# Token and weight transposes in fp16, and a new order of all four engines' calls, in an mLSTM and quantised-FFN block

## The chip, the cores and the metric

The kernel runs on the 8 cores of one Trainium2 chip. Each core does 8 of the 64 sequences by itself; nothing is exchanged. The time is the device time of the slowest core in microseconds (us). Engines: PE is TensorE (matmuls; PEld its weight loads), DVE is VectorE, ACT is ScalarE, POOL is GpSimd, SP issues the DMAs. The engines run side by side, each through its own list of instructions in order, and wait for each other by semaphores.

## The reference

Per sequence of 128 tokens with 256 features:

```python
q = layernorm(x); k = v = ctx
ig, fg = gates([q, k, v])                       # 8 heads each
cs = cumsum(log_sigmoid(fg))
D = exp(cs[s] - cs[t] + ig[t] - rowmax)         # lower triangle
C = (q_h @ k_h.T / sqrt(32)) * D
h = C / (max(|C.sum(-1)|, exp(-rowmax)) + 1e-6) @ v_h
x = x + layernorm(h) * ln_scale

def bit_linear(x, w):                           # 8 bit rows, ternary weights
    xq = round(x * 127 / max|x|) * max|x| / 127
    wq = clip(round(w / mean|w|), -1, 1) * mean|w|
    return xq @ wq.T
y = bit_linear(layernorm(x), w1)                # 256 -> 1024
y = silu(depthwise_conv1d(y, taps of 3) + b)
x = x + bit_linear(y, w2)                       # 1024 -> 256
```

## The kernel before

A core holds all its 8 sequences in SBUF and runs them through three stages that overlap. All four compute engines have a list of some 45 to 197 calls, written out by hand; a call such as `weigh(i, c)` holds its semaphore waits and one to eight instructions. The list is the order: a call whose wait is not over holds everything behind it on its engine.

**Front (0 to 28 us).** x, ctx, w1 and w2 come in over SP's queue. DVE normalises x (`norm_x(i)`), PE transposes pairs of sequences (`turn_qk(u)`, u = 0 to 7; `UNIT` says that 0, 1, 4, 5 are of ctx and 2, 3, 6, 7 of x), ACT copies them out of PSUM (`copy_qk(u)`) and spreads q over the heads (`spread_heads(i)`, four instructions). PE makes the gates of four sequences in four calls (`gate(0)` to `gate(3)`, then 4 to 7). From them ACT takes `log_sigmoid(g)`, DVE the running sums and maxima (`gate_min`, `gate_sums`, `gate_max`, `gate_parts`, `floor_logs`, `spread_parts`) that become the exponents. `fill_keys`, `fill_rows` and `clear_heads` set constants.

**Cell (28 to 68 us), per sequence i and half c of the heads.** PE: `exponents(i, c)`, `score(i, c)`, `values(i)`. ACT: `decays(i, c)`, an exp of what `exponents` left in PSUM. DVE: `weigh(i, c)` multiplies scores and decay, then `row_sum`, `normaliser`, `inverse`, `cell_rows`, `cell_stats`, `cell_moments`, `weigh_cell`. POOL: `finish_cell`. In between the weights are made ready: ACT sums |w| (`sum_weights(k)`), PE adds it up (`total_weights`), DVE makes the scale (`weight_factors`), ACT rounds (`round_weights(w)`, by adding a large constant, `MAGIC`), DVE clips to three levels (`cut_weights(w)`), PE transposes (`turn_weights(w, k)`, eight calls of four transposes), ACT copies out of PSUM and subtracts the constant (`copy_weights`). The rows of x go through `norm_mid`, `quantise_mid`, `dequantise_mid`, `high` and `low` (an fp16 pair), `turn_ffn_in` (four fp16 transposes) and `copy_xt`.

**FFN (65 to 113 us).** The eight sequences go as 4, 2 and 2 (index q), the hidden features as 8 chunks c. PE `hidden(q, c)`; ACT `middle_tap`, `right_part`; DVE `left_tap`, `right_tap`; POOL `add_right` (the convolution). PE `turn_hidden(i, half)`, ACT `silu(i, half)`, DVE `token_max` and `token_scale(p)` (the last instructions of it are a reciprocal and the output's factor), POOL `quantise(n)` (multiplies and adds `MAGIC`), PE `turn_back(n, half)` (16 calls of four transposes), ACT `round_back(n, half)`, PE `ffn_out(n)`, DVE `finish(n)`, and SP stores.

`turn_weights` and `turn_back` transpose fp32 numbers of the form MAGIC + integer with `ident_f`; the copies behind them take MAGIC away again.

Of the kernel before, what the change touches and what calls it, by code (L numbers as in the profile page):

```python
# [12 lines left out]
ALU = mybir.AluOpType  # L13
ACT = mybir.ActivationFunctionType
# [9 lines left out]
MASKED = -1e30  # L24
LN_EPS = 1e-5
# [16 lines left out]
def build_program(nc, x, ctx_in, igate_w, igate_b, fgate_w, fgate_b, ln_scale, w1, conv_w, conv_b, w2, out):  # L42
# [29 lines left out]
    with ExitStack() as stack:  # L72
# [273 lines left out]
        def _(pe):  # L346
# [72 lines left out]
            def turn_weights(w, k):  # L419
# [131 lines left out]
            def turn_back(n, half):  # L551
# [40 lines left out]
            turn_qk(3)  # L592
            turn_qk(4)
            gate(2)
            turn_qk(5)
            gate(3)
            turn_qk(6)
            score(0, 0)
            score(0, 1)
            gate(4)  # L600
# [5 lines left out]
            turn_floor(0)  # L606
            gate(7)
            exponents(1, 0)
            exponents(1, 1)
            values(0)  # L610
            score(1, 0)
            score(1, 1)
            exponents(2, 0)
            exponents(2, 1)
            score(2, 0)
            score(2, 1)
            exponents(3, 0)
            values(1)
            exponents(3, 1)
            score(3, 0)  # L620
            score(3, 1)
            values(2)
            exponents(4, 0)
            exponents(4, 1)
            total_weights()
            values(3)
            exponents(5, 0)
            exponents(5, 1)
# [64 lines left out]
            turn_back(0, 0)  # L693
            hidden(2, 1)
            turn_back(0, 1)
            turn_hidden(5, 0)
            turn_back(1, 0)
            turn_back(1, 1)
            hidden(2, 2)
# [19 lines left out]
            ffn_out(3)
# [13 lines left out]
        def _(act):  # L733
# [86 lines left out]
            def round_weights(w):  # L820

                act.wait_ge(w_factor, 1)
                act.activation(w_raw[:, w, :], w_raw[:, w, :], ACT.Copy, bias=MAGIC,
                               scale=w_scale[:, w:w + 1]).then_inc(w_rounded[w], 1)

            def copy_weights(w, k):
# [3 lines left out]
                src = turn_bank[j % 2][:]  # L830
# [6 lines left out]
                act.activation(to, src, ACT.Copy, bias=-MAGIC).then_inc(w_ev, 1)  # L837
# [59 lines left out]
            def round_back(n, half):  # L897
# [788 lines left out]
```

## Time and profile before

| | |
|---|---|
| median of 2 runs | 116.71 us (116.5 to 116.93) |
| the profiled execution | 116.29 us |
| its span, slowest core | 114.5 us (the 8 cores: 113.3 to 114.5) |
| busy in the span | PE 101.1 us, 88%; DVE 90.2, 79%; ACT 95.7, 84%; POOL 54.3, 47%; PE weight loads 74.7, 65% |
| granted TensorE clock | 1.0 of full on six cores, 0.997 on two |
| transposes in question | L430 32 of weights, L564 64 of tokens (L508 is the fp16 `turn_ffn_in`) |
| DMA | 5.62 MB; busy in the first 20 us and, a little, in the last 14 |

The span runs from the first to the last instruction; the device time holds some 1.8 us around it. Matmuls on PE overlap, so PE's busy time and the mean length of one matmul say less than the distance between starts. In a row of the timeline or the groups, "idle before" is the time that the engine waited ahead of it, and the arrow names what released it.

### The profile page before, as it was taken

The page shows a single profiled execution, that of the slowest core. Times are in us where ns is not written, and L with a number is a line of the kernel's source. Part 1 is how long each engine was busy: PE and PEld are TensorE (multiplying, and loading weights), DVE is VectorE, ACT ScalarE, POOL GpSimd, SP SyncE. Part 2 cuts the span into 40 slices and gives each one's busy share as a digit, 9 for nine tenths or more (in the row PEclk, how much of TensorE's full clock was granted, in tenths as well). Part 3 has the DMA queues.
Part 4 walks back from the last instruction along what each step waited for, and adds up shares of the span by engine and source line. Part 5 has one row for each costly group of instructions (what it writes and reads, how often), then busy time and mean ns, then how long its engine had stood idle before and what let it go on. Part 6 is the DMA issues. An engine that isn't in the chain of part 4 may idle for free.

```text
span 114.5 us, 2141 instructions; the slowest of 8 cores (113.3 to 114.5 us)
## 1 busy us (share of the span) xinstructions
PE 101.1 (88%) x687; PEld 74.7 (65%) x693; DVE 90.2 (79%) x242; ACT 95.7 (84%) x185; POOL 54.3 (47%) x97
## 2 busy tenths in 40 slices
PE   0994989986999999999999999898878899998990
PEld 0993966744837687458967466266556687997880
DVE  1505943863999988998999899999999999988141
ACT  0995299999999998984999998799999999996540
POOL 7833950000000776976987613566144938440600
PEclk9999999999999999999999999999999999999999
DMA  1889999000000000000000000000000000011213
GB/s 15 209 153 315 328 296 221 3 4 3 3 1 3 4 7 0 0 3 0 0 0 6 0 3 0 0 0 0 6 0 0 0 3 0 0 45 52 92 50 139
DMA packets 7187, 5.62 MB, mean 49 GB/s; under 512 B 2680, under 2 KB 6904, under 8 KB 7176
## 3 DMA queue, kind: packets, MB, share of 16 engines
q1 hardware_dynamic: 7072, 5.43, 17.4%
q10 hardware_dynamic: 104, 0.05, 0.5%
q8 instruction: 6, 0.10, 0.4%
q14 instruction: 5, 0.04, 0.1%
HBM read 4.39 MB, written 1.05 MB: 48 GB/s over the span
## 4 chain that ended last, share of the span: by engine, by line
PE 34%; DVE 32%; ACT 14%; DMA 8%; issue 5%; POOL 4%; SPq 0%; DVEq 0%; ACTq 0%; POOLq 0%
DMA ctx_rows<-in_ctx 8%; ACT q_heads L793 7%; PE score L479 6%; PE bank L493 6%; DVE hid L1423 6%; PE bank L564 5%; DVE hid L1430 3%; PE bank L581 3%; ACT qk L760 3%; DVE mx L1437 3%; DVE cmat L1315 3%; DVE xn L1412 2%; PE hidden L527 2%; PE bank L403 2%; DVE mx L1396 2%
## 5 line engine op out<-in xcount | busy, mean ns | idle before, releaser
L1103 POOL TENSOR_SCALAR ve<-mv 128x1 f32<-128x1 f32 (+2 forms) x14 | 3.1, 218 | 29.0 <-DVE mv L1359 23.4
L493 PEld LDWEIGHTS bank<-vals,cmat 128*128 128x128 f32 x128 | 15.3, 192 | 1.3 <-issue 0.5
L479 PE MATMUL score<-q_heads,qk 128*128 128x512 f32 x32 | 15.6, 603 | 0.0
L493 PE MATMUL bank<-vals,cmat 128*128 128x33 f32 x128 | 15.2, 273 | 0.0
L793 ACT ACTIVATE q_heads<-qk 32x256 f32<-32x256 f32 x32 | 13.2, 412 | 0.4
L527 PE MATMUL hidden<-xt,w1t 128*128 128x256 f16 (+1 forms) x64 | 11.5, 312 | 1.8 <-DVE hid L1430 1.1
L1158 POOL TENSOR_SCALAR tok<-tok,q 128x1024 f32<-128x1024 f32 x8 | 8.9, 1125 | 8.4 <-DVE q L1448 8.4
L1315 DVE SCALAR_TENSOR_TENSOR cmat<-score,decay 128x512 f32<-128x512 f32 x16 | 10.8, 683 | 2.1 <-ACT decay L844 1.8
L1104 POOL TENSOR_TENSOR rs<-ve,half_neg 128x1 f32<-128x1 f32 (+2 forms) x14 | 11.7, 835 | 1.2
L1153 POOL TENSOR_TENSOR hid<-hid,right 128x254 f32<-128x254 f32 (+1 forms) x9 | 7.2, 805 | 9.9 <-DVE hid L1423 9.9
L903 ACT ACTIVATE hq<-bank 128x512 f16<-128x512 f32 x16 | 9.3, 611 | 3.1 <-PE bank L564 3.0
L527 PEld LDWEIGHTS hidden<-xt,w1t 128*128 128x128 f16 x64 | 5.6, 97 | 7.3 <-DVE hid L1423 2.7
L877 ACT ACTIVATE hid<-hidden,conv_bias,tap 128x256 f32<-128x256 f32 (+1 forms) x16 | 10.0, 651 | 0.4 <-PE hidden L527 0.2
L1437 DVE TENSOR_REDUCE mx<-tok 128x2 f32<-128x1024 f32 x8 | 9.7, 1213 | 0.5 <-ACT tok L894 0.5
L564 PE MATMUL bank<-ident_f,tok 128*128 128x128 f32 x64 | 9.0, 274 | 0.4 <-ACT hq L903 0.3
L1423 DVE SCALAR_TENSOR_TENSOR hid<-hidden,tap,hid 128x254 f32<-128x254 f32 (+1 forms) x16 | 9.1, 572 | 0.0
L479 PEld LDWEIGHTS score<-q_heads,qk 128*128 128x128 f32 x32 | 5.4, 190 | 4.4 <-issue 4.0
L351 PE MATMUL bank<-ident_f 128*128 128x128 f32 x28 | 5.4, 380 | 3.0 <-POOL ident_h L1079 3.0
L564 PEld LDWEIGHTS bank<-ident_f,tok 128*128 128x128 f32 x64 | 7.2, 141 | 1.1 <-issue 0.7
L351 PEld LDWEIGHTS bank<-ident_f 128*128 128x128 f32 x28 | 5.2, 292 | 3.0 <-POOL ident_h L1079 3.0
L1143 POOL TENSOR_TENSOR halves<-xn,halves 128x256 f16<-128x256 f32 x8 | 5.8, 734 | 2.0 <-ACT halves L860 1.9
L581 PE MATMUL bank<-w2t,hq 128*128 128x256 f16 x48 | 6.1, 272 | 0.1
(154 smaller groups left out, 256.8 us busy)
## 6 DMA issues: line engine op xcount, KB each, us to landing
x_in<-in_x SPq DMA_DIRECT2D x2, 512.0 KB, 8.8
ctx_rows<-in_ctx SPq DMA_DIRECT2D x2, 512.0 KB, 9.8
hid<-in_w SPq DMA_DIRECT2D x1, 1024.0 KB, 14.6
hid<-in_w SPq DMA_DIRECT2D x2, 512.0 KB, 12.1
out<-mid SPq DMA_DIRECT2D x2, 256.0 KB, 2.1
out<-mid SPq DMA_DIRECT2D x4, 128.0 KB, 2.3
keys<-parts SPq DMA_DIRECT2D x18, 2.0 KB
ln_row<-in_ln_scale SPq DMA_DIRECT2D x1, 128.0 KB, 8.9
```

The costliest lines, as they stand in the source:

```text
L351: pe.matmul(to, ident_f[:], ident_f[:], start=True, stop=True)
L479: pe.matmul(b_score[:, c, :], qk[:, i, KC + c, :], q_heads[:, i % RING, c].rearrange("p r s -> p (r s)"), start=True, stop=True).then_inc( ...
L493: mm = pe.matmul(b_cell[:, CELL * h:CELL * (h + 1)], cmat[:, i % 2, h // HALF, h % HALF, :], vals[:, i, h, :], start=True, stop=True)
L527: mm = pe.matmul(chunk_bank(q, c), w1t[:, k % KC, c * P:(c + 1) * P], xt[:, g, k, at], start=k == 0, stop=k == 2 * KC - 1)
L564: mm = pe.transpose(back_bank[half][:, k * P:(k + 1) * P], tok[:, n % SEQS, c * P:(c + 1) * P], ident_f[:])
L581: mm = pe.matmul(out_bank[n], hq[:, c, i * S:(i + 1) * S], w2t[:, c, :], start=c == 0 and not second, stop=c == HC - 1 and not first)
L793: ins = act.activation(q_heads[rows, i % RING, :, r, :], qk[rows, i, 0:KC, :], ACT.Copy)
L877: act.activation(chunk(q, c), chunk_bank(q, c), ACT.Identity, bias=conv_bias[:, c:c + 1], scale=tap[:, c, 1:2]).then_inc(mid_tap, 1)
L1104: return pool.tensor_tensor(rs[:, lo:lo + n], ve[:, lo:lo + n], half_neg[:, 0:n], ALU.pow)
L1315: dve.scalar_tensor_tensor(out=cmat[:, i % 2, c], in0=b_score[:, c, :].rearrange("p (r s) -> p r s", r=HALF), scalar=DH ** -0.5, in1=decay ...
L1423: dve.scalar_tensor_tensor(out=t[:, :, 1:], in0=h[:, :, :S - 1], scalar=tap[:, c, 0:1], in1=t[:, :, 1:], op0=ALU.mult, op1=ALU.add).then_i ...
L1437: dve.tensor_reduce(mx4[:, g, at:at + 2, half], tok[:, at:at + 2, half * HID // 2:(half + 1) * HID // 2], AX.X, ALU.max, apply_absolute_va ...
```

## The change

Rows and weights are quantised with another constant: `HALF_MAGIC = MAGIC + 0x6600`. An fp32 number near 1.5 x 2^23 has a step of one, so MAGIC + 0x6600 + q, q an integer of at most 128 in size, holds in its lower 16 bits the bit pattern of the fp16 number 1536 + q. `low_half` views every second 16-bit element, and `turn_weights` and `turn_back` transpose this view with the fp16 identity into an fp16 view of the same PSUM bank: the count of transposes and their shapes stay, the type changes, and the load reads two bytes out of every four. The copies behind them read fp16 and subtract 1536.

```diff
+HALF_ONE = 1536.0
+HALF_MAGIC = MAGIC + 0x6600
...
+        def low_half(ap):
+
+            return ap.bitcast(F16).rearrange("p (n two) -> p n two", two=2)[:, :, 0]
...
-                    mm = pe.transpose(turn_bank[j % 2][:, m * P:(m + 1) * P], w_raw[:, w, at:at + P], ident_f[:])
+                    mm = pe.transpose(turn_bank[j % 2][:].bitcast(F16)[:, m * P:(m + 1) * P],
+                                      low_half(w_raw[:, w, at:at + P]), ident_h[:])
...
-                    mm = pe.transpose(back_bank[half][:, k * P:(k + 1) * P], tok[:, n % SEQS, c * P:(c + 1) * P],
-                                      ident_f[:])
+                    mm = pe.transpose(back_bank[half][:].bitcast(F16)[:, k * P:(k + 1) * P],
+                                      low_half(tok[:, n % SEQS, c * P:(c + 1) * P]), ident_h[:])
...
-                act.activation(w_raw[:, w, :], w_raw[:, w, :], ACT.Copy, bias=MAGIC,
+                act.activation(w_raw[:, w, :], w_raw[:, w, :], ACT.Copy, bias=HALF_MAGIC,
...
-                src = turn_bank[j % 2][:]
+                src = turn_bank[j % 2][:].bitcast(F16)[:, 0:4 * P]
...
-                act.activation(to, src, ACT.Copy, bias=-MAGIC).then_inc(w_ev, 1)
+                act.activation(to, src, ACT.Copy, bias=-HALF_ONE).then_inc(w_ev, 1)
...
-                dve.tensor_scalar(w_raw[:, w, :], w_raw[:, w, :], MAGIC - 1.0, MAGIC + 1.0, ALU.max,
+                dve.tensor_scalar(w_raw[:, w, :], w_raw[:, w, :], HALF_MAGIC - 1.0, HALF_MAGIC + 1.0, ALU.max,
...
             clear_heads()
-            fill_keys()
-            fill_rows()
             place_gate_weights()
             copy_qk(0)
             copy_qk(1)
+            fill_rows()
             copy_qk(2)
+            copy_qk(3)
             spread_heads(0)
-            copy_qk(3)
+            log_sigmoid(0)
```

The same calls, with the same waits, stand in a new order in all four lists. Three places follow. The new file is a few lines longer, so a line number of before stands 6 or 7 lower than that of the same statement now.

PE in the front, from `turn_qk(2)` to `score(0, c)`: L389 (now L395) is `turn_qk`, L403 (L409) `gate`, L479 (L486) `score`. Before:

```order
L389 MATMUL bank0<-ident_f,xn 128x128 x4
L389 MATMUL hidden<-ident_f,xn 128x128 x4
L389 MATMUL bank3<-ident_f,ctx_rows 128x128 x4
L403 MATMUL bank1<-qk,gate_wt 64x128 x4
L389 MATMUL bank2<-ident_f,ctx_rows 128x128 x4
L403 MATMUL bank1<-qk,gate_wt 64x128 x4
L389 MATMUL bank3<-ident_f,xn 128x128 x4
L479 MATMUL score<-q_heads,qk 128x512 x2
```

Of the change:

```order
L395 MATMUL bank0<-ident_f,xn 128x128 x4
L395 MATMUL hidden<-ident_f,xn 128x128 x4
L409 MATMUL bank1<-qk,gate_wt 64x128 x8
L395 MATMUL bank3<-ident_f,ctx_rows 128x128 x4
L395 MATMUL bank2<-ident_f,ctx_rows 128x128 x4
L486 MATMUL score<-q_heads,qk 128x512 x2
L395 MATMUL bank3<-ident_f,xn 128x128 x4
L409 MATMUL hidden<-qk,gate_wt 64x128 x4
```

`gate(2)` and `gate(3)` (the x8) moved ahead of the two transposes of ctx, and `score(0, c)` ahead of `turn_qk(6)`.

ACT, from `copy_qk(6)` (before) or `copy_qk(4)` (now) to the first `decays`: L760 (L767) is `copy_qk`, L793 (L800) `spread_heads`, L811 (L818) `floor_of`, L818 (L825) `sum_weights`, L844 (L851) `decays`. Before:

```order
L760 ACTIVATE qk<-bank3 128x2x256
L793 ACTIVATE q_heads<-qk 32x2x128 x4
L760 ACTIVATE qk<-bank2 128x2x256
L793 ACTIVATE q_heads<-qk 32x2x128 x4
L811 ACTIVATE floor_exp<-floor_log 32x128
L793 ACTIVATE q_heads<-qk 32x2x128 x4
L844 ACTIVATE decay<-bank0 128x512
```

Of the change:

```order
L767 ACTIVATE qk<-bank3 128x2x256
L767 ACTIVATE qk<-bank2 128x2x256
L800 ACTIVATE q_heads<-qk 32x2x128 x4
L767 ACTIVATE qk<-bank3 128x2x256
L825 ACTIVATE tok,w_abs<-hid 128x2048
L767 ACTIVATE qk<-bank2 128x2x256
L851 ACTIVATE decay<-bank0 128x512
L851 ACTIVATE decay<-hidden 128x512
L818 ACTIVATE floor_exp<-floor_log 32x128
```

Three `spread_heads` and `floor_of(0)` moved behind the first `decays`, and `sum_weights(0)` came ahead of it.

DVE at the end: L1461 (L1468) is `finish`, L1437 (L1444) `token_max`, L1446 to L1449 (L1453 to L1456) `token_scale(3)`. Before:

```order
L1437 TENSOR_REDUCE mx<-tok 128x2 x2
L1461 SCALAR_TENSOR_TENSOR mid<-bank,out,mid 128x256
L1446 TENSOR_REDUCE top<-mx 128x2
L1447 TENSOR_SCALAR deq<-top 128x2
L1448 RECIPROCAL q<-deq 128x2
L1449 TENSOR_SCALAR out<-deq,w_mean 128x2
L1461 SCALAR_TENSOR_TENSOR mid<-bank,out,mid 128x256 x3
```

Of the change:

```order
L1444 TENSOR_REDUCE mx<-tok 128x2 x2
L1453 TENSOR_REDUCE top<-mx 128x2
L1454 TENSOR_SCALAR deq<-top 128x2
L1455 RECIPROCAL q<-deq 128x2
L1456 TENSOR_SCALAR out<-deq,w_mean 128x2
L1468 SCALAR_TENSOR_TENSOR mid<-bank,out,mid 128x256 x4
```

`finish(2)` moved behind `token_scale(3)`.

## Rows read from the trace of the kernel before

**Rows 1.** Busy us (and instructions) of each engine in four stretches, TensorE clock, DMA.
```profile
core 0: us, PE busy (x) PEld busy (x) DVE busy (x) ACT busy (x) POOL busy (x), PEclk, DMA share, GB/s
...
50.00:60.00 10.00, 9.95 (x76) 7.89 (x75) 9.41 (x29) 7.75 (x18) 8.32 (x14) 1.00 0.00 1
...
70.00:80.00 10.00, 8.94 (x56) 5.13 (x56) 10.00 (x25) 9.03 (x17) 6.33 (x9) 1.00 0.00 0
80.00:90.00 10.00, 8.10 (x61) 5.29 (x59) 9.90 (x24) 9.84 (x23) 4.30 (x9) 1.00 0.01 2
...
100.00:110.00 10.00, 9.52 (x86) 8.56 (x84) 6.33 (x15) 6.82 (x14) 3.84 (x4) 1.00 0.16 54
```

**Rows 2.** Groups by line and shape: busy us, mean ns of one, idle before.
```profile
L564 PE MATMUL bank<-ident_f,tok 128*128 128x128 f32 x64 | 9.0, 274 | 0.4 <-ACT hq L903 0.3
...
L508 PE MATMUL bank<-ident_h,halves 128*128 128x128 f16 x32 | 3.0, 221 | 1.0 <-POOL halves L1143 0.8
...
L493 PEld LDWEIGHTS bank<-vals,cmat 128*128 128x128 f32 x128 | 15.3, 192 | 1.3 <-issue 0.5 <-DVE hcell L1348 0.2
...
L793 ACT ACTIVATE q_heads<-qk 32x256 f32<-32x256 f32 x32 | 13.2, 412 | 0.4
```

**Rows 3.** Timeline of PE, fp16 and fp32 transposes: start us, length us, count.
```profile
88.04 0.40 PE L508 MATMUL bank<-ident_h,halves 128*128 128x128 f16 x4 [0.24 <-POOL halves L1143]
...
90.99 0.60 PE L564 MATMUL bank<-ident_f,tok 128*128 128x128 f32 x4
```

**Rows 4.** Timeline of ACT, front.
```profile
7.30 1.90 ACT L780 ACTIVATE rows<-head_of 24x2048 bf16<-24x2048 bf16 x1
...
14.03 0.60 ACT L760 ACTIVATE qk<-bank 128x512 f32<-128x512 f32 x1 [2.21 <-PE bank L389]
...
16.37 0.60 ACT L760 ACTIVATE qk<-hidden 128x512 f32<-128x512 f32 x1
...
19.20 0.36 ACT L801 ACTIVATE softp<-bank,gate_bias 32x128 f32<-32x128 f32 x1
...
27.18 0.60 ACT L844 ACTIVATE decay<-bank 128x512 f32<-128x512 f32 x1
...
30.33 1.91 ACT L818 ACTIVATE tok<-hid 128x2048 f32<-128x2048 f32 x1
```

**Rows 5.** Timeline of DVE: first gate step, last exponent step, first `weigh`.
```profile
19.59 0.34 DVE L1262 TENSOR_SCALAR zmin<-bank,gate_bias 32x128 f32<-32x128 f32 x1 [1.74 <-ACT softp L801]
...
23.50 1.27 DVE L1298 TENSOR_TENSOR rows<-parts,head_neg 96x512 bf16<-96x512 bf16 x2
...
27.88 1.29 DVE L1315 SCALAR_TENSOR_TENSOR cmat<-score,decay 128x512 f32<-128x512 f32 x2 [1.78 <-ACT decay L844]
```

**Rows 6.** Timeline of PE: `gate(3)`, `exponents(0, 0)`, `values(5)`, `values(6)`.
```profile
17.02 1.09 PE L403 MATMUL bank<-qk,gate_wt 128*64 128x128 f32 x8 [0.55 <-ACT qk L760]
...
24.32 0.38 PE L469 MATMUL bank<-rows,keys 96*128 96x512 bf16 x1
...
54.72 1.97 PE L493 MATMUL bank<-vals,cmat 128*128 128x33 f32 x16
...
60.52 1.87 PE L493 MATMUL bank<-vals,cmat 128*128 128x33 f32 x16
```

**Rows 7.** The load of w1: its issue on SP's timeline; size and us to landing.
```profile
3.06 1.75 SPq L323 DMA_DIRECT2D hid<-in_w  x1
...
hid<-in_w SPq DMA_DIRECT2D x1, 1024.0 KB, 14.6
```

**Rows 8.** Timeline of the end: DVE, POOL, PE.
```profile
103.51 1.22 DVE L1437 TENSOR_REDUCE mx<-tok 128x2 f32<-128x1024 f32 x1 [0.24 <-ACT tok L894]
...
105.42 0.17 DVE L1448 RECIPROCAL q<-deq 128x2 f32<-128x2 f32 x1
...
105.68 2.22 POOL L1158 TENSOR_SCALAR tok<-tok,q 128x1024 f32<-128x1024 f32 x2 [4.06 <-DVE q L1448]
...
106.45 1.03 PE L581 MATMUL bank<-w2t,hq 128*128 128x256 f16 x8
...
111.93 0.48 DVE L1461 SCALAR_TENSOR_TENSOR mid<-hidden,out,mid 128x256 f32<-128x256 f32 x1 [0.43 <-PE hidden L581]
```

More of the change, by code:

```diff
@@ L592, in _ @@
             turn_qk(3)
+            gate(2)
+            gate(3)
             turn_qk(4)
-            gate(2)
             turn_qk(5)
-            gate(3)
-            turn_qk(6)
             score(0, 0)
             score(0, 1)
+            turn_qk(6)
             gate(4)
@@ L605, in _ @@
             exponents(0, 1)
-            turn_floor(0)
             gate(7)
             exponents(1, 0)
+            turn_floor(0)
+            score(1, 0)
             exponents(1, 1)
             values(0)
-            score(1, 0)
             score(1, 1)
             exponents(2, 0)
+            score(2, 0)
             exponents(2, 1)
-            score(2, 0)
+            values(1)
             score(2, 1)
             exponents(3, 0)
-            values(1)
+            total_weights()
+            values(2)
+            score(3, 0)
             exponents(3, 1)
-            score(3, 0)
             score(3, 1)
-            values(2)
             exponents(4, 0)
+            values(3)
+            turn_weights(0, 0)
             exponents(4, 1)
[L625 to L628, printed above, removed]
             score(4, 0)
@@ L693, in _ @@
             turn_back(0, 0)
+            turn_back(0, 1)
+            turn_hidden(4, 0)
             hidden(2, 1)
-            turn_back(0, 1)
+            turn_back(1, 0)
             turn_hidden(5, 0)
-            turn_back(1, 0)
+            hidden(2, 2)
             turn_back(1, 1)
-            hidden(2, 2)
             hidden(2, 3)
@@ L1030, in _ @@
             round_back(0, 0)
+            round_back(0, 1)
+            silu(4, 0)
             middle_tap(2, 1)
-            round_back(0, 1)
             right_part(2, 1)
-            silu(4, 0)
+            middle_tap(2, 2)
             silu(5, 0)
-            middle_tap(2, 2)
             middle_tap(2, 3)
@@ L1042, in _ @@
             round_back(1, 0)
+            round_back(1, 1)
             middle_tap(2, 5)
@@ L1182, in _ @@
             rstd_cell(6)
+            low(4)
             add_right(0, 1)
-            low(4)
+            rstd_cell(7)
+            add_right(0, 3)
             low(5)
-            add_right(0, 3)
-            rstd_cell(7)
+            rstd_mid(3)
             add_right(0, 5)
-            rstd_mid(3)
             add_right(1, 1)
@@ L1486, in _ @@
             gate_min(1)
+            floor_rows(0)
             gate_sums(1)
             gate_max(1)
+            weigh(1, 0)
             gate_parts(1)
             row_sum(0)
-            weigh(1, 0)
+            floor_logs(1)
             normaliser(0)
-            weigh(1, 1)
             inverse(0)
@@ L1496, in _ @@
             cell_rows(0)
-            weigh(2, 0)
-            weigh(2, 1)
+            weigh(1, 1)
             cell_stats(0)
@@ L1501, in _ @@
             cell_moments(0)
-            floor_logs(1)
+            weigh(2, 0)
+            row_sum(1)
             weigh_cell(0)
-            row_sum(1)
             normaliser(1)
@@ L1507, in _ @@
             cell_rows(1)
+            weigh(2, 1)
+            weight_factors()
             cell_stats(1)
-            weigh(3, 0)
             cell_moments(1)
-            weigh(3, 1)
-            weigh_cell(1)
             mid_stats(0)
@@ L1515, in _ @@
             normaliser(2)
+            weigh_cell(1)
             inverse(2)
+            weigh(3, 0)
             cell_rows(2)
             cell_stats(2)
-            weight_factors()
+            weigh(3, 1)
+            cut_weights(0)
             cell_moments(2)
-            mid_stats(1)
             weigh_cell(2)
-            mid_moments(0)
             row_sum(3)
@@ L1571, in _ @@
             row_sum(6)
+            weigh(7, 0)
             normaliser(6)
```

290 lines of the change are left out of this document (144 added, 146 removed).

## The prediction

> **What bounds the kernel now.** I read the busy time of each engine by stretch first [rows 1]. From 50 to 60 us TensorE (PE) is busy 9.95 of 10 us and VectorE (DVE) 9.41. From 70 to 90 us DVE is busy 10.00 and 9.90 while PE drops to 8.94 and 8.10, and ScalarE (ACT) lies between them. So there are two regimes: up to about 60 us PE hands work to DVE almost without a pause; after that DVE is the bound and PE waits for it. From 100 us on no engine but PE is near full (DVE 6.33, ACT 6.82): a serial chain. PE time saved early reaches the end only by bringing DVE forward; saved from 60 to 100 us it is worth almost nothing; saved in the last 10 us it counts if nothing else is late.
>
> Then the timelines of the front. ACT's first `decays` call stands at 27.18 us [rows 4] and DVE's first `weigh` at 27.88, after 1.78 us of idle [rows 5]. Since DVE hardly stops later, this start matters as much as the price of any instruction.
>
> **The transposes.** 24 groups of four transposes change from fp32 to fp16: 8 of weights (`turn_weights`), 16 of tokens (`turn_back`). Matmuls overlap, so the mean of one is not its cost; the pace is. Four fp32 transposes span 0.60 us where one lasts 0.274, so they start every (0.60 - 0.274)/3 = 0.109 us; four packed fp16 ones (`turn_ffn_in`) span 0.40 where one lasts 0.221: every 0.060 us [rows 2, 3]. A group saves 4 x 0.049 = 0.20 us of PE, 24 groups 4.7 us.
>
> What no row shows is an fp16 load of every second element (`low_half`). From below it is bounded by the packed 0.060, from above by the slowest load of 128 columns here, 0.192 us, of the fp32 `values` [rows 2]; at 0.109 nothing would be gained. I take 0.060: shape and type are those of `turn_ffn_in`, and the bytes spanned are those that the fp32 load fetches whole at 0.109, so anything much above that is unlikely. The Trainium skill ("SBUF — State Buffer", the note on cachelines) says that access keeps its full rate while at least two elements fall in a 16-byte line; here four do, and by that rule the sum would be the same. No run here shows it yet.
>
> ACT's copies out of PSUM, POOL's quantising and DVE's cut keep their shapes; only a constant and the PSUM type change. I cost them at nothing.
>
> **The new order, front.** I walked the new order by hand: a call starts when its engine is free and its last wait is over, about 0.1 us after the release, and lasts as in the rows.
> - `fill_rows` (1.90 us) goes behind `copy_qk(1)`. It runs from 11.8 to 13.7 us, in a hole of 2.21 us that ends when PE hands over the third `copy_qk` at 14.03 [rows 4]. Free.
> - `copy_qk(3)` now stands ahead of `spread_heads(0)` and starts at 14.5 instead of 16.37. PE has `gate(2)` and `gate(3)` ahead of `turn_qk(4)`, so `gate(3)` runs from 15.7 to 16.8 instead of from 17.02 [rows 6]. `log_sigmoid(0)`, no longer behind `copy_qk(4)` and `spread_heads(1)`, starts at 16.95 instead of 19.20 [rows 4]: 2.25 us earlier.
> - On DVE `gate_min(0)` comes at 17.4 instead of 19.59. Three `norm_x` calls now lie between the gate steps and take 0.6 us of that back; the last `spread_parts` ends near 23.2, where it was 24.77 [rows 5].
> - Between `copy_qk(5)` and `decays(0, 0)` three `spread_heads` calls go away to later (four pieces of 0.412 us, 1.7 us a call [rows 2]) and `sum_weights(0)` comes in (1.91 us [rows 4]). ACT is there at 23.6 and waits for PE's exponents. PE's own queue sets these: they start at 23.2, and the bank is done at 24.0 (24.70 before [rows 6]). So `decays(0, 0)` starts at 24.1 instead of 27.18: 3.1 us. `sum_weights(0)` waits for w1, issued at 3.06 us and 14.6 us on its way [rows 7]: landed at 17.7, over 3 us before ACT asks.
>
> ACT owes 3 x 1.7 - 1.9 = 3.2 us of moved work. It pays by 49 us: I find `decays(5, 0)`, with what stands behind it in the old order, 0.5 us *late*. It can afford that, since from 50 to 60 us it was busy only 7.75 of 10 [rows 1].
>
> **The middle.** PE is the packed engine. It starts the exponents 0.7 us earlier and skips about 1.0 us of waiting for `decays` that it had between 25 and 28 us; I lose none of it before `exponents(5, 0)`: 1.7 us ahead. The links that decide from there: `weight_factors` at 36.7, `round_weights(0)` from 37.5 to 39.5, `cut_weights(0)` from 41.2 to 42.3, first `turn_weights` at 42.4, between `values(3)` and `exponents(4, 1)`, where it holds nobody. `weigh(4, 1)` at 45.3 releases the second half of `values(4)` at 46.1, `weigh(5, 1)` at 50.3 that of `values(5)` at 51.0. Five weight groups save 5 x 0.20 = 1.0 us, and 0.3 us of waits between them go: `values(5)`, which started at 54.72, starts at 50.6, and with what changed places around it (`score(6, 0)` and one weight group now follow) it is 3.0 us ahead. The last three weight groups save 0.6 us more, which `values(6)` loses in waiting for `weigh(6, 1)`: 57.5 instead of 60.52 [rows 6], 3.0 us again. From there all four engines keep that lead in my walk: `hidden(0, 0)` at 62.2, `token_max(0, 0)` at 77.1. DVE is full from here to 98 us with nearly its old order, so 3.0 us is carried, and the `turn_back` groups in that stretch add nothing, since PE has waits to spare [rows 1].
>
> **The tail.** `token_scale(3)` goes ahead of `finish(2)` (0.48 us) and `silu(7, 1)` ahead of a `round_back`. The last maximum began at 103.51 and its reciprocal at 105.42 [rows 8]; now the maximum follows the one before it without a wait, from 100.0 to 101.2, the reciprocal is near 101.5, and POOL's last two `quantise` (2.22 us) end at 104.0. `ffn_out(4)` waits for `finish(3)`, which now stands behind `token_scale(3)`: 102.85 instead of 106.45, 3.6 us earlier. Behind it PE was packed to the end; four fp16 groups there save 0.8 us, of which 0.2 goes in waiting for `round_back`. The last `finish` comes at 107.7 instead of 111.93 [rows 8]: 4.2 us, made of 3.0 (body), 0.6 (order of the tail), 0.6 (fp16 in the tail).
>
> **The sum.** My walk has no hesitation of any queue; I give back 0.4 us for that and keep 3.8. Span 114.5 - 3.8 = 110.7. The profiled execution took 116.29, so 112.5; the median shown, 116.71, lies 0.42 above it: **112.9 us**.
>
> **Rivals.**
> - *The strided load runs at the fp32 pace.* The order alone remains. Eight weight groups give back 1.6 us in the packed stretch and the tail 0.6: 3.8 - 2.2 = 1.6, time 115.1. For it: the load touches as many bytes as the fp32 one. Against: the type and the count of elements are those of the 0.060 row. Chance 0.10.
> - *The lead is lost between 60 and 98 us.* DVE and ACT are both over 90% busy, so a new wait costs in full. `quantise_mid(5)` and `dequantise_mid(5)` come late now (I place `copy_xt(5)` at 75.4 and `hidden(1, 0)`, which needs it, right behind), and POOL has `low` and `add_right` in another order. Three waits of 0.6 us give back 1.8: 114.7; twice that, 116.5. Against: in my walk DVE finds each operand there, though by margins of only 0.1 to 1 us. Chance 0.20.
> - *Slower: the strided load is dearer than fp32.* Its place is the 48 transposes that stand in packed PE (32 of weights, 16 of the last tokens), its price 48 x (p - 0.109). The order's 1.6 us is used up at p = 0.109 + 1.6/48 = 0.142 us; at the 0.192 of the slowest load the time is 115.1 + 48 x 0.083 = 119.1. For it there is only that no row shows such a load; the fp32 rows argue against it. Chance 0.04.
> - *More than forecast*: no slip, and ACT's and DVE's pauses between 50 and 60 us (2.2 and 0.6) closed further, for 1 us: 116.7 - 5.2 = 111.5 or less. Chance 0.07.
>
> **Numbers.** The forecast, 111.6 to 114.2 by itself, has 0.59. A measurement can tell about 2%, so faster means below 114.4: 0.59, 0.07, and half of the second case, 0.10, make 0.76. Slower (above 119.0) needs the dearest load: 0.03. Within 2% is the rest, 0.21. The range runs from 111.5, where the better case begins, to 115.4, which takes in the fp32 pace and most of a lost lead; some 0.15 is left out.
>
> **What would show it.** In the new profile: four token transposes in 0.40 us (0.60 says the first rival); `decays(0, 0)` near 24.1, first `weigh` near 24.8, `values(5)` near 50.6, `hidden(0, 0)` near 62.2, the last reciprocal near 101.5, the last `finish` near 108. A lead of 3 us at 62 and under 2 at 100 says the second rival. I am wrong if ACT waits long for `floor_logs(1)` near 30 us (I allow 0.8), or if w1 lands after 21 us.

## The result, and the profile after

The changed kernel takes 112.52 us (median of 11 runs, 111.86 to 114.39) where the kernel before takes 116.87 on the same chip (10 runs): ratio 0.963, 95% interval 0.958 to 0.967, so 4.3 us or 3.7% faster. The prediction said 112.9, with 111.5 to 115.4 as its range. The profiled execution took 112.35 us, its slowest core 110.3. Medians are over all executions; ratios and counts of cores leave out the slow ones, those with one die over 1% longer than the other at a lower clock, or with a time over 1.5% above the fastest of the same kernel.

The cores do not start alike, so a fair reading compares equal ones. Core 0 of the profile before made its first `copy_qk` at 10.73 us, core 0 of the profile after at 10.69. First ScalarE's timeline there, against [rows 4]:

```profile
11.79 1.90 ACT L787 ACTIVATE rows<-head_of 24x2048 bf16<-24x2048 bf16 x1
13.98 0.60 ACT L767 ACTIVATE qk<-bank 128x512 f32<-128x512 f32 x1 [0.28 <-PE bank L395]
...
16.81 0.36 ACT L808 ACTIVATE softp<-bank,gate_bias 32x128 f32<-32x128 f32 x1
...
21.17 1.91 ACT L825 ACTIVATE tok<-hid 128x2048 f32<-128x2048 f32 x1
...
24.06 0.60 ACT L851 ACTIVATE decay<-bank 128x512 f32<-128x512 f32 x1 [0.41 <-PE bank L476]
```

`fill_rows` fits into the hole, `log_sigmoid(0)` is at 16.81 instead of 19.20, and `decays(0, 0)` at 24.06 instead of 27.18. Next TensorE's timeline of the same core, the middle and the end, against [rows 3], [rows 6] and [rows 8]:

```profile
14.63 1.96 PE L409 MATMUL bank<-qk,gate_wt 128*64 128x128 f32 x16 [0.25 <-ACT qk L767]
...
47.93 0.39 PE L436 MATMUL bank<-ident_h,hid 128*128 128x128 f16 x4
...
50.51 1.70 PE L500 MATMUL bank<-vals,cmat 128*128 128x33 f32 x14
...
57.47 1.92 PE L500 MATMUL bank<-vals,cmat 128*128 128x33 f32 x16
59.23 0.39 PE L515 MATMUL bank<-ident_h,halves 128*128 128x128 f16 x4
60.12 0.89 PE L515 MATMUL bank<-ident_h,halves 128*128 128x128 f16 x8 [0.51 <-ACT xt L872]
60.85 1.08 PE L486 MATMUL score<-q_heads,qk 128*128 128x512 f32 x2
61.79 1.02 PE L534 MATMUL hidden<-xt,w1t 128*128 128x512 f16 x4
...
98.98 0.39 PE L571 MATMUL bank<-ident_h,tok 128*128 128x128 f16 x4
...
102.11 1.03 PE L588 MATMUL bank<-w2t,hq 128*128 128x256 f16 x8
```

Four strided fp16 transposes take 0.39 us (L436, L571), as the packed ones do (L515), and not the 0.60 of fp32. DVE's timeline of the end, against [rows 8]:

```profile
97.83 2.44 DVE L1444 TENSOR_REDUCE mx<-tok 128x2 f32<-128x1024 f32 x2
...
100.69 0.17 DVE L1455 RECIPROCAL q<-deq 128x2 f32<-128x2 f32 x1
...
106.95 0.48 DVE L1468 SCALAR_TENSOR_TENSOR mid<-hidden,out,mid 128x256 f32<-128x256 f32 x1 [0.54 <-PE hidden L588]
```

The last two maxima run without a wait, and the last `finish` is 4.98 us earlier than in [rows 8]. But core 0 is not the slowest. Stretches of ten us, against [rows 1], of core 0:

```profile
core 0: us, PE busy (x) PEld busy (x) DVE busy (x) ACT busy (x) POOL busy (x), PEclk, DMA share, GB/s
50.00:60.00 10.00, 9.55 (x76) 6.83 (x74) 9.37 (x31) 9.97 (x24) 7.29 (x13) 1.00 0.00 0
60.00:70.00 10.00, 9.09 (x54) 4.99 (x56) 9.39 (x26) 9.56 (x17) 5.03 (x11) 1.00 0.01 2
70.00:80.00 10.00, 8.62 (x58) 5.62 (x58) 9.96 (x23) 10.00 (x21) 4.83 (x9) 1.00 0.00 0
80.00:90.00 10.00, 8.68 (x81) 6.53 (x80) 9.79 (x26) 10.00 (x24) 5.34 (x8) 1.00 0.01 2
```

and of core 7, the slowest:

```profile
60.00:70.00 10.00, 9.88 (x51) 5.33 (x50) 8.34 (x25) 8.71 (x15) 3.94 (x9) 0.83 0.00 1
```

Two things are new. ScalarE, 7.75 of 10 us busy from 50 to 60 before, is busy 9.56 to 10.00 of each 10 us from 50 to 90. And on core 7 the granted clock is 0.83 in one stretch. Its TensorE timeline, and two finer stretches, show where:

```profile
59.62 1.05 PE L515 MATMUL bank<-ident_h,halves 128*128 128x128 f16 x8 [0.51 <-ACT xt L872]
60.47 2.02 PE L486 MATMUL score<-q_heads,qk 128*128 128x512 f32 x2
62.28 1.70 PE L534 MATMUL hidden<-xt,w1t 128*128 128x512 f16 x4
```

```profile
58.00:60.00 2.00, 1.49 (x16) 1.17 (x15) 1.93 (x8) 1.96 (x5) 1.24 (x2) 1.00 0.00 0
60.00:62.00 2.00, 1.89 (x7) 0.95 (x7) 1.83 (x7) 1.89 (x4) 1.65 (x6) 0.55 0.00 0
```

`score(7, 1)` takes 2.02 us where core 0 takes 1.08: the lower of the two levels, 1.2 instead of 2.4 GHz, for a few us, right behind pauses in which TensorE waited for `copy_xt`. It costs core 7 1.25 us: its last `finish` starts 97.52 us after its first `copy_qk`, that of core 0 96.27.

### The profile page after: what moved, and what is told of

Its sections match the earlier page's. It is cut to its first block, busy times and chain, and to the rows that moved or that the text cites. A ratio compares the mean times of both kernels' runs of the same rounds, so it can differ in the third digit from the quotient of the medians.

```text
span 110.3 us, 2147 instructions; the slowest of 8 cores (108.5 to 110.3 us)
## 1 busy us (share of the span) xinstructions
PE 99.2 (90%) x693; PEld 71.3 (65%) x693; DVE 87.8 (80%) x242; ACT 94.8 (86%) x185; POOL 52.7 (48%) x97
## 4 chain that ended last, share of the span: by engine, by line
PE 45%; ACT 38%; issue 8%; DVE 4%; POOL 3%; POOLq 0%; ACTq 0%
PE hidden L534 6%; ACT q_heads L800 6%; PE bank L357 6%; ACT hid L884 5%; ACT decay L851 5%; PE bank L588 4%; ACT tok L901 4%; PE hidden L409 4%; PE bank L409 4%; PE bank L571 4%; PE score L486 3%; ACT xn L862 2%; ACT xn L856 2%; PE bank L395 2%; PE score L534 2%
## 5 line engine op out<-in xcount | busy, mean ns | idle before, releaser
L486 PE MATMUL score<-q_heads,qk 128*128 128x512 f32 x32 | 17.6, 644 | 0.0
L534 PE MATMUL hidden<-xt,w1t 128*128 128x256 f16 (+1 forms) x64 | 12.7, 325 | 1.5 <-ACT xt L872 0.7
L800 ACT ACTIVATE q_heads<-qk 32x256 f32<-32x256 f32 x32 | 13.2, 411 | 0.3
L884 ACT ACTIVATE hid<-hidden,conv_bias,tap 128x256 f32<-128x256 f32 (+1 forms) x16 | 11.1, 716 | 1.3 <-PE hidden L534 1.3
L910 ACT ACTIVATE hq<-bank 128x512 f16<-128x512 f16 x16 | 9.5, 654 | 2.0 <-PE bank L571 1.9
L1111 POOL TENSOR_TENSOR rs<-ve,half_neg 128x1 f32<-128x1 f32 (+2 forms) x14 | 10.0, 711 | 1.2
L1444 DVE TENSOR_REDUCE mx<-tok 128x2 f32<-128x1024 f32 x8 | 9.7, 1212 | 0.0
L1150 POOL TENSOR_TENSOR halves<-xn,halves 128x256 f16<-128x256 f32 x8 | 5.3, 671 | 9.0 <-ACT halves L867 9.0
L357 PE MATMUL bank<-ident_f 128*128 128x128 f32 x28 | 6.3, 424 | 2.9 <-POOL ident_h L1086 2.9
L357 PEld LDWEIGHTS bank<-ident_f 128*128 128x128 f32 x28 | 6.0, 331 | 2.9 <-POOL ident_h L1086 2.9
L486 PEld LDWEIGHTS score<-q_heads,qk 128*128 128x128 f32 x32 | 5.5, 200 | 1.6 <-issue 1.0
L534 PE MATMUL score<-xt,w1t 128*128 128x256 f16 (+1 forms) x32 | 5.7, 299 | 1.0 <-DVE hid L1437 0.6
L571 PE MATMUL bank<-ident_h,tok 128*128 128x128 f16 x64 | 5.6, 218 | 0.6 <-ACT hq L910 0.6
```

The costliest lines, as they stand in the source:

```text
L357: pe.matmul(to, ident_f[:], ident_f[:], start=True, stop=True)
L486: pe.matmul(b_score[:, c, :], qk[:, i, KC + c, :], q_heads[:, i % RING, c].rearrange("p r s -> p (r s)"), start=True, stop=True).then_inc( ...
L534: mm = pe.matmul(chunk_bank(q, c), w1t[:, k % KC, c * P:(c + 1) * P], xt[:, g, k, at], start=k == 0, stop=k == 2 * KC - 1)
L571: mm = pe.transpose(back_bank[half][:].bitcast(F16)[:, k * P:(k + 1) * P], low_half(tok[:, n % SEQS, c * P:(c + 1) * P]), ident_h[:])
L800: ins = act.activation(q_heads[rows, i % RING, :, r, :], qk[rows, i, 0:KC, :], ACT.Copy)
L884: act.activation(chunk(q, c), chunk_bank(q, c), ACT.Identity, bias=conv_bias[:, c:c + 1], scale=tap[:, c, 1:2]).then_inc(mid_tap, 1)
```

## The experiments

Device times are medians; the kernel before took 116.65, 116.7 and 116.53 us beside the three sets. The table gives events on cores of full clock in each profiled execution: starts in us after the core's first `copy_qk`, median over these cores. Most of them agree to 0.2 us within one kernel; one core of e3 and one of e9 come 0.45 us later. "End" is the end of the last `finish`.

| kernel | decays(0, 0) | values(5) | hidden(0, 0) | first token_max | last but one reciprocal | last reciprocal | end | device us |
|---|---|---|---|---|---|---|---|---|
| before | 16.46 | 43.98 | 54.43 | 70.27 | 87.79 | 94.69 | 101.68 | 116.87 |
| changed | 13.38 | 39.82 | 51.10 | 65.84 | 83.96 | 89.99 | 96.73 | 112.52 |
| e1_order_only | 13.38 | 40.54 | 52.28 | 66.77 | 85.12 | 91.72 | 99.27 | 114.73 |
| e2_fp16_only | 16.47 | 43.99 | 54.42 | 70.26 | 87.75 | 94.50 | 100.85 | 116.06 |
| e3_weights_fp32 | 13.38 | 40.54 | 52.28 | 66.77 | 84.89 | 90.91 | 97.65 | 112.60 |
| e4_tokens_fp32 | 13.38 | 39.83 | 51.12 | 65.86 | 84.20 | 90.81 | 98.36 | 113.87 |
| e12_first_tokens_fp32 | 13.38 | 39.83 | 51.11 | 65.84 | 84.17 | 90.77 | 97.51 | 113.11 |
| e6_old_tail | 13.38 | 39.83 | 51.12 | 65.85 | 83.97 | 90.71 | 97.06 | 112.33 |
| e5_spread_early | 16.25 | 41.87 | 53.15 | 67.88 | 86.01 | 92.04 | 98.77 | 117.9 |
| e9_fill_again | 13.38 | 39.83 | 51.11 | 65.83 | 83.95 | 89.97 | 96.70 | 111.07 |

**Order and type apart.** e1_order_only is the changed kernel with weights and tokens in fp32 again:

```diff
-                    mm = pe.transpose(turn_bank[j % 2][:].bitcast(F16)[:, m * P:(m + 1) * P],
-                                      low_half(w_raw[:, w, at:at + P]), ident_h[:])
+                    mm = pe.transpose(turn_bank[j % 2][:, m * P:(m + 1) * P], w_raw[:, w, at:at + P], ident_f[:])
...
-                    mm = pe.transpose(back_bank[half][:].bitcast(F16)[:, k * P:(k + 1) * P],
-                                      low_half(tok[:, n % SEQS, c * P:(c + 1) * P]), ident_h[:])
+                    mm = pe.transpose(back_bank[half][:, k * P:(k + 1) * P], tok[:, n % SEQS, c * P:(c + 1) * P],
+                                      ident_f[:])
```

with the constants to match. e3_weights_fp32 has the first hunk alone, e4_tokens_fp32 the second alone. e2_fp16_only keeps fp16 and has the four old lists of calls.

> The new order of all four engines, but every transpose of weights and tokens in fp32 with the old constant. My account of the gain (4.3 us between 116.87 and 112.52) gives the order alone 1.6 to 2 us: 114.9 to 115.3 us, with values(5) about 1 us later than in the changed kernel and the last finish 2.2 us later. Rival, that the order is nearly all of the gain and fp16 is hidden: 112.5 to 113.3. Rival, that the order pays only together with the shorter transposes: 116 or more.

> The old order of all four engines with fp16 transposes. PE is packed from 28 to 60 us, so the eight weight groups should bring the cell stage forward by up to 1.6 us, and the tail groups add 0.3 to 0.6: 114.7 to 115.6 us if both reach the end. Rival, that the old lists wait for DVE, POOL or ACT at the places where the weights are turned, so that PE's time falls into waits: 116.0 to 116.8.

> The changed kernel with the eight weight groups back in fp32 (tokens stay fp16). Theory: 8 x 0.20 us in the packed stretch come back, 114.0 to 114.2 us, with values(5) 1.0 us later. Rival, that the weights' time was hidden: 112.5 to 112.9.

> The changed kernel with the sixteen token groups back in fp32 (weights stay fp16). Theory: the twelve groups ahead of 100 us cost nothing, since DVE is full there, the last four cost 0.6 us: 113.1 us. Rival, that PE's queue delays the silu chain and all sixteen count for something: 114 or more.

Measured, as ratio to before: e1 0.984 (0.979 to 0.988), e2 0.995 (0.991 to 1.000), e3 0.967 (0.961 to 0.973), e4 0.976 (0.971 to 0.981). Of the expectations, e1's account holds nearly (114.73 us, `values(5)` 0.72 us later and the end 2.54). For e2 and e3 the rivals hold in device time. For e4 neither does: 113.87 us lies 0.8 above the theory and just under the rival, and the rival's mechanism is the one found below. At the table's end the order alone is worth 101.68 - 99.27 = 2.41 us, the weights' fp16 in the new order 97.65 - 96.73 = 0.92, the tokens' 98.36 - 96.73 = 1.63; together 4.96, and 101.68 - 96.73 = 4.95 is what both make. In the old order the weights' fp16 is worth nothing at `hidden(0, 0)` (54.42 against 54.43). The time saved falls into a wait: in e2, core 0, `values(5)` now stands behind a pause of 0.70 us for VectorE, where the kernel before had none [rows 6]:

```profile
54.35 1.97 PE L500 MATMUL bank<-vals,cmat 128*128 128x33 f32 x16 [0.70 <-DVE hcell L1355]
```

So the type pays through the order. And in device time the weights' 0.92 us all but vanishes: e3 takes 112.60, the changed kernel 112.52. 25 of 112 cores of the changed kernel (with its second set of runs, below) have a mean clock below 0.99, of e2 26 of 64, of e1 and e3 together 1 of 80, of before 2 of 272. Where such a core's trace is kept, it can be seen where its clock was low. In the changed kernel, e4, e6 and e12 it is the same place on all nine cores, from about 60 to 64 us. In e2 there are two: core 0 right behind the 0.70 us above, and core 4 at 16 us, behind 2.02 us of waiting for a load of ctx, where no fp16 transpose of the change has run yet. Core 0's stretch:

```profile
56.00:58.00 2.00, 2.00 (x15) 1.41 (x15) 1.93 (x6) 1.86 (x4) 1.77 (x4) 0.55 0.00 0
```

**Which tokens.** e12_first_tokens_fp32 puts only the tokens of sequences 0 to 3 back, the eight groups before 98 us:

```diff
+                    if n < SEQS:
+                        mm = pe.transpose(back_bank[half][:, k * P:(k + 1) * P], tok[:, n % SEQS, c * P:(c + 1) * P],
+                                          ident_f[:])
+                    else:
...
-                pool.tensor_scalar(tok[:, n % SEQS, :], tok[:, n % SEQS, :], q4[:, n:n + 1], HALF_MAGIC, ALU.mult,
+                pool.tensor_scalar(tok[:, n % SEQS, :], tok[:, n % SEQS, :], q4[:, n:n + 1], MAGIC if n < SEQS else HALF_MAGIC, ALU.mult,
```

> The changed kernel with the tokens of sequences 0 to 3 quantised and transposed in fp32 as before the change, and those of 4 to 7 in fp16: eight groups of four transposes, all before 98 us, cost 0.20 us more each. The prediction's step: these groups add nothing, since PE has waits to spare there: last finish within 0.2 us of 96.7 after the first copy_qk, device time 112.5. Rival (with all tokens in fp32 the second-last reciprocal came 0.24 us later and the last one 0.82 us later, because ScalarE waited 0.68 us for turn_hidden(7, 0) behind these groups): last reciprocal and last finish 0.6 to 0.9 us later, device time 113.2.

Measured 113.11 us; the last reciprocal and the end are both 0.78 us later. The rival's size is right, but ScalarE waits for something else than it says. In this kernel's timelines, PE first and then ACT, core 0, the fp32 groups (L572) are `turn_back(2, 1)`, `(3, 0)` and `(3, 1)`, with `turn_hidden` calls (L554) between them. The second ACT row is `silu(7, 0)`:

```profile
93.56 0.60 PE L572 MATMUL bank<-ident_f,tok 128*128 128x128 f32 x4
93.99 0.60 PE L554 MATMUL score<-ident_f,hid 128*128 128x128 f32 x4
94.43 0.60 PE L572 MATMUL bank<-ident_f,tok 128*128 128x128 f32 x4
94.87 0.60 PE L554 MATMUL bank<-ident_f,hid 128*128 128x128 f32 x4
95.30 0.60 PE L572 MATMUL bank<-ident_f,tok 128*128 128x128 f32 x4
```

```profile
94.70 0.62 ACT L905 ACTIVATE tok<-score 128x512 f32<-128x512 f32 x1
96.00 0.60 ACT L905 ACTIVATE tok<-bank 128x512 f32<-128x512 f32 x1 [0.68 <-PE bank L572]
```

Its bank, from `turn_hidden(7, 0)`, is ready at 95.47, but `silu(7, 0)` has a second wait: it writes where the rows of sequence 3 lie, so `turn_back(3, 1)` must have read them, and that ends at 95.90.

```python
                act.wait_ge(tok_psum, t + 1)
                if half == 0 and i >= SEQS:
                    act.wait_ge(back_psum, 2 * (i - SEQS) + 2)
```

In the changed kernel, core 0, `turn_back(3, 1)` (the first row) ends 86.15 us after the first `copy_qk` instead of 86.91, and ScalarE goes almost straight on:

```profile
96.46 0.38 PE L571 MATMUL bank<-ident_h,tok 128*128 128x128 f16 x4
96.13 0.68 ACT L901 ACTIVATE tok<-score 128x512 f32<-128x512 f32 x1
96.94 0.60 ACT L901 ACTIVATE tok<-bank 128x512 f32<-128x512 f32 x1
```

Of the 0.78 us, 0.21 is there at the last but one reciprocal already. The other 1.63 - 0.78 = 0.85 us is of the tokens of 4 to 7.

**The tail's order.** e6_old_tail:

```diff
+            finish(2)
             token_scale(3)
-            finish(2)
...
-            silu(7, 0)
             round_back(3, 0)
+            silu(7, 0)
             silu(6, 1)
-            silu(7, 1)
             round_back(3, 1)
+            silu(7, 1)
```

> The changed kernel with the old order in its last 15 us: finish(2) ahead of token_scale(3), and the old places of silu(7, 0), silu(7, 1) among the round_back calls. Theory, from the sum of the prediction: the last reciprocal 0.4 to 0.7 us later, the last finish 0.6 us later, device time 113.1. Rival (the end is paced by the sixteen round_back copies on ACT, which is packed from 70 us on, and these calls are the same in both orders): last finish within 0.2 us, device time 112.5.

Measured 112.33 us, not to be told from the changed kernel. The last reciprocal is 0.72 us later, the end only 0.33: the tail's order does what was said to the reciprocal, and over half of it is lost behind it. For the end, the theory's 0.6 and the rival's 0.2 both miss.

**The front.** e5_spread_early undoes one piece of ScalarE's order:

```diff
             copy_qk(6)
-            sum_weights(0)
+            spread_heads(2)
             copy_qk(7)
+            spread_heads(3)
+            spread_heads(4)
             decays(0, 0)
...
-            spread_heads(2)
+            sum_weights(0)
```

> The changed kernel with one piece of its ACT order undone: three spread_heads calls ahead of decays(0, 0) again, sum_weights(0) behind decays(1, 0) again. In the changed kernel decays(0, 0) starts 13.4 us after the first copy_qk. Here ACT has 3 x 1.7 - 1.9 = 3.2 us more ahead of it, so it starts near 16.1, and the first weigh near 16.8. Theory (the start of DVE's and ACT's cell work is worth its full shift once the engines behind it are full): values(5) 1.5 to 2.5 us later than 39.8, hidden(0, 0) 1.5 to 2.5 us later than 51.1, device time near 114.5. Rival (ACT owes this work anyway, and pays it back by 49 us because it has pauses between 50 and 60 us, so that only PE's own exponents matter): hidden(0, 0) within 0.5 us of 51.1, device time 112.3 to 113.0.

Measured 117.9 us (117.3 over the executions on which the ratio rests), ratio 1.007 (1.002 to 1.012): this one piece takes back the whole gain and more. On the cores of full clock it costs 98.77 - 96.73 = 2.04 us, carried from `values(5)` to the end, as the theory had it. The rest neither the theory nor the rival had. TensorE's timeline of core 5, which ended last:

```profile
26.36 0.39 PE L457 MATMUL bank<-mask,ident_b 128*128 128x512 bf16 x1 [1.89 <-ACT decay L851]
...
28.64 0.63 PE L457 MATMUL hidden<-mask,ident_b 128*128 128x512 bf16 x1
...
29.91 3.46 PE L500 MATMUL bank<-vals,cmat 128*128 128x33 f32 x16
```

and its stretches:

```profile
26.00:28.00 2.00, 1.64 (x6) 0.74 (x7) 1.56 (x3) 1.89 (x6) 0.00 (x0) 1.00 0.00 0
28.00:30.00 2.00, 2.00 (x7) 0.73 (x4) 1.87 (x6) 1.97 (x3) 0.00 (x0) 0.50 0.00 0
...
36.00:38.00 2.00, 2.00 (x4) 0.53 (x3) 1.14 (x4) 0.60 (x1) 0.74 (x2) 0.50 0.02 3
38.00:40.00 2.00, 2.00 (x18) 1.95 (x16) 0.53 (x1) 1.46 (x3) 0.00 (x0) 0.94 0.02 3
```

TensorE waits 1.89 us for `decays(0, 0)`, and some 2 us later its clock is at half for some 10 us, with a fully busy TensorE. Four of the eight cores have a mean clock of 0.985, their clock at half for 3 to 4 us from 27 or 28 us on, and core 5 one of 0.956. The other three keep the full clock, and all eight have the same pause of 1.9 us: it does not decide the drop alone.

**Is it the pause?** e11_spread_early_fill is e5 with the pause filled:

```diff
             gate(7)
+            keep_warm(5)
             exponents(1, 0)
```

> The kernel of e5_spread_early with five extra matmuls of constants behind gate(7), some 1.45 us, in the pause of 1.90 us in which TensorE waits for the late decays(0, 0). In e5_spread_early the clock was at half right behind this pause on more than half of the cores, and the device time was 117.3. Theory (of its 4.8 us, 2.0 are the later start of decays and 2.8 are the lowered clock behind the pause): lowered clock at 28 us gone, spans of undisturbed cores 111.1 as there, device time 113.2 to 114.5 (the drops at 60 us can stay). Rival (the drop is not set off by the pause): half of the cores lowered again, device time near 117.

Measured 113.64 us (113.14 to 113.8), 3.7 less than e5's 117.3, with the same events on the cores of full clock (end 98.73). 5 of 40 cores have a mean clock below 0.99, where e5 has 26 of 48. The profile of its slowest core:

```profile
25.81 1.38 PE L357 MATMUL bank<-ident_f 128*128 128x128 f32 x10
27.77 0.39 PE L457 MATMUL bank<-mask,ident_b 128*128 128x512 bf16 x1 [0.58 <-ACT decay L852]
```

```profile
26.00:28.00 2.00, 1.42 (x12) 1.12 (x12) 0.19 (x1) 1.95 (x5) 0.00 (x0) 1.00 0.01 1
28.00:30.00 2.00, 2.00 (x8) 0.78 (x7) 1.91 (x5) 1.86 (x6) 0.00 (x0) 1.00 0.00 0
```

Matmuls whose result nobody reads, in the same pause, are worth 3.7 us. The theory holds: most of the low clocks of e5 follow that pause.

**The same at 60 us.** e7_fill and e9_fill_again are one kernel, the changed one with three extra matmuls of constants in the pauses before the drop of core 7. e8_after_again is the changed kernel beside e7.

```diff
+            def fill_decay(n):
+                pe.wait_ge(decayed, 2 * B - 1)
+                for k in range(n):
+                    pe.matmul(b_dec[:], ident_b[:], mask[:].rearrange("p j s -> p (j s)"), start=True, stop=True)
...
             turn_ffn_in(1)
+            fill_decay(2)
             turn_ffn_in(2)
+            fill_decay(1)
             turn_ffn_in(3)
```

> The changed kernel with three extra matmuls on TensorE, of constants into the exponents' bank, which nobody reads: two ahead of turn_ffn_in(2), one ahead of turn_ffn_in(3), in the pauses near 59 to 60 us where TensorE waits for copy_xt. They change no output. Theory (the granted clock of some cores falls to half because TensorE pauses there, and this costs the core near 1 us and sets the slowest core): no core with a mean clock below 0.99, spans of the undisturbed cores near 109.2 as before, device time 111.5 to 112.0. Rival (the lowered clock has another cause, as the loads of TensorE's neighbours or the chip): as many cores with a lowered clock as without the extra matmuls, about 1 in 5, device time 112.5 or, if the extra matmuls lie on the path, up to 113.2.

> The changed kernel itself, unchanged, beside the three others on the same chip, as their common measure. Expected: 112.5 us, undisturbed cores with a span near 109.2, and about 1 core in 5 whose mean clock is below 0.99, with a span near 110.3.

> The kernel of e7_fill once more, to count cores. There no core of 40 had its lowered clock at 60 us, and the four that had one had it at 11 to 15 us, behind a pause of 1.58 us ahead of the gates' first transposes. Theory (the extra matmuls take away the drop at 60 us, which is 1 us on the core; the one at 11 us is another, and rare): no core with a lowered clock between 55 and 70 us and a span of 110 to 111; where no core has the early one, device time 111.0 to 111.5; with it, near 113. Rival (that there was none at 60 us in e7_fill was chance): a quarter of the cores at spans of 110.2 to 110.6, device time 112.5.

e8 gave 112.52 us, ratio 0.964 (0.960 to 0.968). e9 gave 111.07 (110.87 to 111.48), ratio 0.953 (0.949 to 0.957), and none of its 48 cores a mean clock below 0.99. e7 gave 111.05 in one run and 113.07 to 113.53 in the other four (median 113.08): each of these had one core of span 111.3 to 111.6 and mean clock 0.985. In the one whose trace is kept the clock is low at 11 us; where it was low in the other three is not known. Stretches of e9's slowest core, against those of core 7 above:

```profile
58.00:60.00 2.00, 1.93 (x20) 1.47 (x20) 1.93 (x8) 2.00 (x6) 1.04 (x2) 1.00 0.00 0
60.00:62.00 2.00, 2.00 (x14) 0.86 (x12) 1.83 (x7) 1.79 (x5) 1.68 (x5) 1.00 0.00 0
```

The events of the table are the same to 0.03 us, so the matmuls are free. They are worth 1.4 us of device time (1.3 by the two ratios; e8 and e9 ran on different chips). That all of it is the granted clock is not shown. The two executions of the changed kernel without a core below 0.99 took 112.40 and 112.52 us. And of the cores at 0.99 or more, 18 of 87 have spans above 109.6 us (up to 111.1) in the changed kernel, none of 56 in e7 and e9. One other stretch differs in the kept traces, from the end of the last `finish` to the end of the span, in which the last stores are on their way: 2.1 to 2.4 us on most cores and on all of e9, 2.93 on one of e8, and 3.47 on core 1 of e3, the core that ended last there. Whether this makes up the rest is open.

**The drop at 11 us.** e10_fill_front is e9 with `keep_warm(WARM + 2)` for `keep_warm(WARM)` at the start.

> The kernel of e7_fill with two more matmuls of constants ahead of turn_gate_weights, at the start, some 0.6 us of TensorE in the pause that was 1.58 us long on the core with the early drop, and that is short or absent on the others. Theory (the early drop follows this pause too): fewer cores with the early lowered clock than the 4 of 40 of e7_fill, undisturbed cores 0 to 0.4 us longer than 109.0, device time 111.0 to 111.6. Rival (the drop at 11 us has nothing to do with the pause): as many as without, device time 111.1 to 113 as it falls.

Measured 111.55 us (111.28 to 111.63). No core of 48 had a drop, but none of e9 beside it had either, so this says nothing on the early drop, whose cause stays open; the device time is 0.5 us longer than e9's. The row that suggested it is TensorE's first call behind the start on e7's core 3, whose clock was at half from 11 to 14 us:

```profile
10.12 0.42 PE L381 MATMUL bank<-ident_f,hid 16*128 16x16 f32 x4 [1.58 <-POOL hid L1113]
```

## Why the prediction came out, and where it did not

The total is right, but not by its steps alone: two of them were wrong, some terms were mis-sized, one thing was absent, and these offset each other. That the sum came within 0.4 us is in part luck.

- **Strided load at the packed pace: right.** (0.39 - 0.219)/3 = 0.057 us from start to start, for 0.060. The first and third rivals are gone, and the second with the lead at 100 us (4.73 us at the last reciprocal of core 0). The Trainium skill ("SBUF — State Buffer", the note on cachelines) had it that this stride keeps its full rate; the trace agrees: the loads of L436 and L571 take 98 and 97 ns, those of the packed L515 100 (core 0).
- **Front: right** to 0.2 us at the calls that the path rests on: `log_sigmoid(0)` 16.81 for 16.95, `decays(0, 0)` 24.06 for 24.1, first `weigh` 24.76 for 24.8. That ScalarE can owe the moved work until 49 us is right too: e5, where it does not owe it, is 2.04 us slower.
- **Middle: right on the events**, `values(5)` 50.51 for 50.6, `values(6)` 57.47 for 57.5, `hidden(0, 0)` 61.79 for 62.2. The split was off: "Eight weight groups give back 1.6 us in the packed stretch" is 1.18 at `hidden(0, 0)` (52.28 - 51.10) and 0.92 at the end; the order, for which the first rival leaves 1.6, is 2.41.
- **"From there all four engines keep that lead": wrong.** On the cores of full clock the lead is 54.43 - 51.10 = 3.33 us at `hidden(0, 0)`, 70.27 - 65.84 = 4.43 at the first `token_max` and 87.79 - 83.96 = 3.83 at the last but one reciprocal. The walk's own `token_max(0, 0)` at 77.1 was 3.9 ahead of the 80.99 of before, so the 3.0 was not carried there either; that term, the body, comes to 4.95 - 0.33 - 0.85 = 3.77. The order makes the growth: in e1 it is from 2.15 to 3.50. What the profile shows is that ScalarE, now 9.97 busy from 50 to 60 us instead of 7.75, has that work behind it; that this is the cause was not tried apart.
- **"The `turn_back` groups in that stretch add nothing, since PE has waits to spare": wrong.** They are worth 0.78 us (e12). In e12, core 0, TensorE has no wait between 90 and 96 us, and the last of four groups there is the one for which a full ScalarE waits. [rows 1] shows 70 to 90 us, where PE does have waits, and leaves out the stretch with these groups, in which the kernel before had next to none:

```profile
90.00:100.00 10.00, 9.88 (x87) 8.82 (x87) 9.79 (x25) 9.87 (x22) 6.39 (x9) 1.00 0.00 1
```

- **Tail: the sum right, its terms not.** "0.6 (order of the tail)" is 0.33 at the end, "0.6 (fp16 in the tail)" is 0.85.
- **"I give back 0.4 us": there was no slip.** The last `finish` of core 0 is at 106.95, 0.75 earlier than the walk, as the fourth rival had it. Of the pauses that this rival closed, ScalarE's did (7.75 to 9.97 busy) and VectorE's did not (9.41 to 9.37). e9's 111.07 us is its time.
- **Absent: the granted clock.** It takes back what was underrated: 112.5 us with it, and with the pauses filled 111.1, which lies below the range. That the weights' fp16 does not show in the device time goes with the counts of low cores, 1 of 40 in e3 and 25 of 112 with fp16: fp32 weight transposes leave a shorter pause and more work for TensorE around it. In e3's profile the pause is this, and the clock stays at full:

```profile
61.37 0.38 PE L514 MATMUL bank<-ident_h,halves 128*128 128x128 f16 x4 [0.39 <-ACT xt L871]
```

Whether it is the 0.39 for 0.51 us or the work ahead of it that keeps the clock up, no run tells apart.

## What to carry to other kernels

Take the price of a faster instruction at the place where somebody waits for it: in the old order eight cheaper weight groups were worth nothing at `hidden(0, 0)`, in the new one 1.2 us, and eight groups in a stretch "with waits to spare" 0.8. Read the busy share of the very stretch in which a term stands, and look for buffers that wait to be read as well as for results. Before costing a pause of TensorE at nothing, look at the granted clock of every core behind it, and try a few matmuls of constants in the pauses: here three of them gave 1.4 us, over half of what the new order gave, while two more at the start gave nothing. Here faster transposes made longer pauses (0.51 us for 0.39, 0.70 for none), so look again after a change that makes TensorE faster.

## What was not expected of the hardware

The granted clock of a busy TensorE falls to 1.2 GHz behind short pauses: for a few us behind a wait of about 0.5 us at 59 us (core 7 of the changed kernel; 25 of 112 of its cores had a mean clock below 0.99), and behind one of 1.9 us at 25 us (26 of 48 cores of e5 below 0.99) for 3 to 4 us on four cores and some 10 on core 5. A pause does not decide it alone: all eight cores of the changed kernel's profile have the same 0.5 us and only core 7 loses its clock, and the kernel before has 0.55 us ahead of `gate(3)` [rows 6] with 2 of 272 cores below 0.99. The Trainium skill ("TensorE: Matmul & The Clock Gate", the section on a second failure mode with PSUM queues) tells of TensorE idling briefly between groups of matmuls and falling back between the two levels; the traces agree, and show that the price is paid by single cores: 1.25 us on core 7. Filling the pauses gave 1.4 us of device time.
